# A transformer block on eight cores: weight preparation spread evenly over both attention stages, per-group value loads, a full-length exp buffer, and a compiler option for weight loads

## The chip, the cores and the metric

The kernel runs on all 8 cores of one Trainium2 chip. The metric is the device time of one execution in microseconds (us), that of the slowest core. No data passes between the cores.

## The reference

Four sequences of 4096 tokens with 2048 features go through one layer: attention with 16 query heads and 4 key/value groups of width 128, causal, and a feed-forward part whose weights are replaced by their signs. In short:

```python
xn = layernorm(x)
q = xn @ Wq + bq; k = xn @ Wk + bk; v = xn @ Wv + bv        # 16, 4 and 4 heads of 128
x = x + softmax(causal(q @ k.T / sqrt(128))) @ v
xq = activation_quant(rms_norm(layernorm(x)))               # rounded to 8-bit steps
x = x + (silu(xq @ sign(W_g).T) * (xq @ sign(W_u).T)) @ sign(W_d).T   # width 8192
```

## The kernel before, in words

Two cores share a sequence. Each computes keys and values of all 32 tiles of 128 tokens, and queries, attention and the feed-forward part of every second tile (16 tiles). Instructions are recorded by `p.op`, which turns the named reads and writes into semaphore waits; each engine runs its instructions in the order in which they are recorded. So the order of the Python code is the order on each engine.

**Stage 1** (the loop over `t`, 32 turns). A tile of x is loaded by SP into `xst` and normalized by DVE and ACT (`ln_chain`). TensorE (PE) transposes it into `xtr` (`transpose16`, line 277), DVE copies it to `xln_fm` (line 281), and 32 matmuls of 512 columns against `Wkv_sb` (line 374) give keys and values in `kvA` or `kvB`. The keys are transposed (`ktr`, line 384) and stay in SBUF as `Kd`; the values go to DRAM (`v_scr`).

**Stage 2** (the loop over `j`, 16 turns, with 2j + 2 key tiles in turn j). The head of a turn is the transposes of line 277 and 256 matmuls against `Wq_sb` (line 449), from which ACT makes `Qg`. Then come four groups `g`. For each pair of key tiles there are two score matmuls (line 507), one exp on ACT into `etb` (line 513), and for each tile and head one matmul of `etb` with the values `v_sb` (`o_ps`, line 484) and one with a column of ones (`den_ps`, line 489). Both matmuls have the same stationary operand, a 128 x 128 piece of `etb`. The `v_sb` loads (line 470) are two for each turn, each with the values of two groups. At the end of a turn ACT issues the store of the result to DRAM (`x_scr<-x1sb`, line 544); SP has queued by then, behind the last group, the next `xst` and `msk` loads and, after them, the `v_sb` loads of the next turn.

**Weight preparation** runs inside both stages. The feed-forward weights come as f32; they must be turned into signs and transposed, and lie in DRAM as `swg_scr`, `swu_scr`, `swd_scr`. The work is cut into 192 preps (64 of `w_g`, 64 of `w_u`, 64 of `w_d`), each of 128 x 2048 elements. One prep is: a load with a cast by POOL (`prep_issue`, line 301, into one of three `wst` buffers), twice eight PE transposes (`wtr`, line 311) each followed by a Sign on ACT (`wtg`, line 316), and a store by POOL (line 320). There is one `wtr` and one `wtg`, so the first Sign of a prep waits until the store of the prep before has landed. `drain_prep(k)` runs k preps in a row, and keeps one load ahead:

```python
while state["issued"] < min(n_prep, state["done"] + 2):
    prep_issue(state["issued"])
```

Below, the preps of one `drain_prep` call are called a burst. Stage 1 calls `drain_prep(2)` in turns 1 to 31 (62 preps). Stage 2 calls `drain_prep(12)` after each turn until all are done: 12 after each of turns 0 to 9, 10 after turn 10, none after turns 11 to 15. A burst stands in the PE order between the last matmuls of a turn and the transposes (line 277) of the next. `Wq_sb` is loaded between the stages by POOL, behind the last store of stage 1.

**Stage 3** is the feed-forward part: 4 groups of 512 tokens, each with line 647 (gate and up, 64 turns of 2 x 16 matmuls) and line 670 (down, 16 turns of 64 matmuls). It begins behind a barrier.

Of the kernel before, what the change touches and what calls it, by code (L numbers as in the profile page):

```python
# [167 lines left out]
def build_program(cfg: Cfg):  # L168
    nc = bass.Bass("TRN2", target_bir_lowering=False)
    NT, NO, EC, H, G, HT, DT, GT, NG = (cfg.NT, cfg.NO, cfg.EC, cfg.H,  # L170
                                        cfg.G, cfg.HT, cfg.DT, cfg.GT, cfg.NG)
    E, FH = cfg.E, cfg.FH
# [11 lines left out]
    d_wd = nc.dram_tensor("w_d", [E, FH], F32, kind="ExternalInput").ap()  # L184
# [13 lines left out]
    p = Prog(nc)  # L198
# [27 lines left out]
    xln_tm = [SB(f"xln_tm{i}", [128, E], BF16) for i in range(2)]  # L226
    xln_fm = [SB(f"xln_fm{i}", [128, E], BF16) for i in range(2)]
    Kd = [SB(f"Kd{g}", [128, NT * 128], BF16) for g in range(G)]
    wst = [SB(f"wst{i}", [128, E], BF16) for i in range(3)]
    wtg = SB("wtg0", [128, E], BF16)  # L230
    sb_savedB = (nc.sbuf_base, nc.sbuf_top)
    Wkv_sb = SB("Wkv_sb", [128, EC, 2 * G * 128], BF16)
# [64 lines left out]

    def prep_issue(k):
        src_ap, scr_ap, ncol, scr_key = prep_srcs[k]
        wb = k % len(wst)  # L300
        p.op("G", lambda g, wb=wb, ncol=ncol, src_ap=src_ap: g.dma_start(
                out=wst[wb][:, 0:ncol], in_=src_ap),
             writes=[("wst", wb)], dma_q="dG")

    def prep_compute(k):
        src_ap, scr_ap, ncol, scr_key = prep_srcs[k]
        wb = k % len(wst)
# [16 lines left out]
    PW = E  # L324
# [5 lines left out]
    PWD = min(PW, FH)  # L330
    for dt in range(DT):
        for hcg in range(FH // PWD):
            prep_srcs.append((
                d_wd[128 * dt:128 * dt + 128, PWD * hcg:PWD * (hcg + 1)],
                d_sd[dt][:, PWD * hcg:PWD * (hcg + 1)], PWD,
                ("dsd", dt, hcg)))
    n_prep = len(prep_srcs)
    state = {"issued": 0, "done": 0}
# [13 lines left out]
    x_t = d_x.rearrange("(n p) e -> n p e", p=128)  # L352

# [7 lines left out]
    for t in range(NT):  # L361
# [77 lines left out]
    for j in range(NO):  # L439
# [24 lines left out]
            ph2_head(j + 1)  # L464

        for g in range(G):
            vb = g // 2
            ob = g % 2
            if g % 2 == 0:
                p.op("Y", lambda y, g=g, vb=vb, nkt=nkt: y.dma_start(  # L470
                        out=v_sb[vb][:, 0:256 * nkt].rearrange(
                            "p (n d) -> p n d", d=256),
                        in_=d_vs[0:nkt, :, 256 * (g // 2):256 * (g // 2) + 256]
                            .transpose([1, 0, 2])),
                     reads=[("dvs", kt) for kt in range(nkt)],
                     writes=[("vsb", vb)], dma_q="dY")

            def pv(te, kt, g=g, vb=vb, ob=ob, nkt=nkt):
                out = []
                st = kt == 0  # L480
                sp = kt == nkt - 1
                kr = kt % 8
                for h in range(4):
                    out.append(te.matmul(  # L484
                        o_ps[ob][:, 128 * h:128 * h + 128],
                        etb[:, 512 * kr + 128 * h:512 * kr + 128 * h + 128],
                        v_sb[vb][:, 256 * kt + 128 * (g % 2):256 * kt + 128 * (g % 2) + 128],
                        start=(st and h == 0), stop=(sp and h == 3)))
                    out.append(te.matmul(  # L489
                        den_ps[:, 4 * g + h:4 * g + h + 1],  # L490
                        etb[:, 512 * kr + 128 * h:512 * kr + 128 * h + 128],
                        onesb[:, 0:1],
                        start=(st and h == 0), stop=(sp and h == 3)))
                return out

            def emit_pv(kt, pv=pv, vb=vb, ob=ob):
                p.op("T", lambda te, kt=kt, pv=pv: pv(te, kt),
                     reads=[("et", kt % 8), ("vsb", vb), ("onesb",)],
                     writes=K_ops[ob] + K_den, waw_free=True)

# [82 lines left out]
    for grp in range(NG):  # L583
# [174 lines left out]
```

How the kernel before makes its waits and increments, by code:

```python
            def emit_engine(ename, engobj):  # L137
                water = dict.fromkeys(sems, 0)
                for rec in by_eng[ename]:
                    for pr in rec.deps:
                        s, v = pr.sem_val
                        if water[s] < v:
                            engobj.wait_ge(sems[s], v)
                            water[s] = v
                    th = throttle.get(rec.idx)
                    if th is not None and water[th[0]] < th[1]:
                        engobj.wait_ge(sems[th[0]], th[1])
                        water[th[0]] = th[1]
                    insts = rec.emit(engobj)
                    if rec.sem_val is not None:
                        s, v = rec.sem_val
                        last = insts[-1] if isinstance(insts, (list, tuple)) else insts
                        last.then_inc(sems[s], 16 if rec.dma_q else 1)
                for q, owner in (("dY", "Y"), ("dA", "S"), ("dG", "G")):
                    if owner == ename:
                        for i in range(self.NPOOL):
                            if totals[(q, i)] > 0 and water[(q, i)] < totals[(q, i)]:
                                engobj.wait_ge(sems[(q, i)], totals[(q, i)])
```

## Time and profile before

| what | value |
|---|---|
| median of the runs shown | 7065.08 us (7064.02 to 7066.14, 2 runs) |
| the profiled execution | 6678.38 us |
| its span on the slowest core | 6676.6 us (all cores 6644.5 to 6676.6 us) |
| mean granted TensorE clock, slowest core | 0.826 |
| PE matmul, busy | 4451.5 us, 67% |
| PE weight loads, busy | 2444.1 us, 37%, 31,680 loads |
| ACT, busy | 1400.5 us, 21% |
| DVE, busy | 922.5 us, 14% |
| matmuls of line 484 and of line 489 | 4352 each |

The profile shows one execution on its slowest core. Its own time is 6678.38 us, of which 1.8 us lie around the span. It is 387 us below the median of the runs. Shares are of the span; an engine's busy time is an average over stages that have different limits, so the stages have to be read one by one.

### The profile page before, as it was taken

To read this page: it belongs to the slowest core of one execution; us is meant where nothing else is said; L and a number is where in the kernel's file an instruction comes from. 1 tells how busy PE (TensorE), PEld (TensorE's weight loads), DVE (VectorE), ACT (ScalarE), POOL (GpSimd) and SP (SyncE) were. 2 spreads that over 40 slices of the span, in tenths; PEclk is the share of its full clock that TensorE was granted. 3 is DMA by queue.
4 is the path that set the end of the run, shared out by engine and by line. 5 is a ranking of instruction groups with operands and counts; after the bars stand their busy time and mean duration, and the time that the engine had idled before them with its cause. 6 is when DMAs were issued, how large, how long until landed. Compare 5 with 4: busy or idle time off the path is not lost.

```text
span 6676.6 us, 80880 instructions; the slowest of 8 cores (6644.5 to 6676.6 us)
## 1 busy us (share of the span) xinstructions
PE 4451.5 (67%) x31229; PEld 2444.1 (37%) x31680; DVE 922.5 (14%) x1744; ACT 1400.5 (21%) x1751; POOL 223.2 (3%) x420
## 2 busy tenths in 40 slices
PE   4555434444444544777388893888956889758889
PEld 2333233333333433555133342333423334323334
DVE  2222201000000000110400004100022000130000
ACT  1222123333334443566100001000001000010000
POOL 1000100000000000000000000000000000000000
PEclk8777656666667766999599996999978999879999
DMA  6555654544444344211133341333422334323344
GB/s 145 138 138 138 141 112 95 127 110 111 103 98 97 79 94 90 58 55 38 55 135 133 136 171 61 122 135 134 168 92 98 135 133 156 128 70 133 133 145 158
DMA packets 242017, 766.92 MB, mean 115 GB/s; under 512 B 20208, under 2 KB 94064, under 8 KB 223216
## 3 DMA queue, kind: packets, MB, share of 16 engines
q10 hardware_dynamic: 89856, 423.66, 17.7%
q0 software_dynamic: 59904, 213.94, 15.2%
q1 hardware_dynamic: 91888, 124.12, 6.0%
q8 instruction: 266, 4.36, 0.3%
q14 instruction: 103, 0.84, 0.0%
HBM read 736.48 MB, written 138.41 MB: 131 GB/s over the span
## 4 chain that ended last, share of the span: by engine, by line
PE 47%; DMA 25%; ACT 13%; issue 8%; DVE 6%; ACTq 1%; DVEq 0%; POOLq 0%; POOL 0%; SPq 0%
PE g_ps L647 14%; DMA swg<-swg_scr 14%; PE d_ps L670 7%; PE x1tr L670 7%; ACT wtg L316 5%; ACT etb L513 5%; DMA swd_scr<-wtg 4%; PE q_ps L449 4%; PE o_ps L484 4%; DMA swg_scr<-wtg 3%; PE wtr L311 3%; PE s L507 3%; PE kvA L374 2%; PE kvB L374 2%; DMA swu_scr<-wtg 1%
## 5 line engine op out<-in xcount | busy, mean ns | idle before, releaser
L647 PE MATMUL g_ps<-xqf,swg 128*128 128x512 bf16 x4016 | 929.8, 382 | 234.4 <-DMA swg<-swg_scr 222.6
L311 PE MATMUL wtr<-sb_identb,wst 128*128 128x128 bf16 x3072 | 352.5, 286 | 992.2 <-ACT wtg L316 825.4
L647 PE MATMUL u_ps<-xqf,swu 128*128 128x512 bf16 x4012 | 919.4, 379 | 4.4
L647 PEld LDWEIGHTS g_ps<-xqf,swg 128*128 128x128 bf16 x4096 | 385.1, 98 | 778.2 <-issue 360.9
L311 PEld LDWEIGHTS wtr<-sb_identb,wst 128*128 128x128 bf16 x3072 | 268.0, 128 | 1067.0 <-issue 1066.7
L513 ACT ACTIVATE etb<-s,sb_c 128x1024 bf16<-128x1024 f32 x544 | 594.8, 1113 | 248.1 <-PE s L507 242.2
L316 ACT ACTIVATE wtg<-wtr 128x1024 bf16<-128x1024 bf16 x384 | 393.8, 1025 | 976.7 <-DMA swd_scr<-wtg 309.4
L484 PE MATMUL o_ps<-v_sb,etb 128*128 128x128 bf16 x4352 | 448.4, 221 | 212.8 <-ACT etb L513 137.6
L647 PEld LDWEIGHTS u_ps<-xqf,swu 128*128 128x128 bf16 x4096 | 400.8, 98 | 483.3
L655 ACT ACTIVATE g_sb<-g_ps 128x512 bf16<-128x512 f32 x256 | 152.9, 597 | 1851.8 <-PE g_ps L647 1851.8
L484 PEld LDWEIGHTS o_ps<-v_sb,etb 128*128 128x128 bf16 x4352 | 384.6, 100 | 410.9 <-issue 405.9
L670 PE MATMUL d_ps<-pgrp,swd 128*128 128x512 bf16 x2004 | 452.7, 384 | 26.1 <-DMA swd<-swd_scr 23.1
L670 PE MATMUL x1tr<-pgrp,swd 128*128 128x512 bf16 x2008 | 445.1, 379 | 2.1
L658 DVE TENSOR_TENSOR pgrp<-u_ps,g_sb 128x512 bf16<-128x512 f32 x256 | 177.0, 691 | 1869.5 <-PE u_ps L647 1869.5
L489 PE MATMUL den_ps<-sb_onesb,etb 128*128 128x1 bf16 x4352 | 418.5, 168 | 0.0
L489 PEld LDWEIGHTS den_ps<-sb_onesb,etb 128*128 128x128 bf16 x4352 | 370.9, 97 | 13.7 <-issue 8.4
L507 PE MATMUL s<-Qg,Kd 128*128 128x512 bf16 x916 | 301.1, 408 | 93.0 <-ACT Qg L458 73.9
L449 PE MATMUL q_ps<-xln_fm,Wq_sb 128*128 128x128 bf16 x4096 | 255.8, 230 | 79.3 <-DMA Wq_sb<-wq_in 52.3
L670 PEld LDWEIGHTS d_ps<-pgrp,swd 128*128 128x128 bf16 x2048 | 202.2, 99 | 272.1 <-issue 36.5
L670 PEld LDWEIGHTS x1tr<-pgrp,swd 128*128 128x128 bf16 x2048 | 200.3, 98 | 241.8
L449 PEld LDWEIGHTS q_ps<-xln_fm,Wq_sb 128*128 128x128 bf16 x4096 | 253.3, 104 | 83.0 <-issue 83.0
L626 PE MATMUL xqtr<-sb_identb,xq_tm 128*128 128x128 bf16 x256 | 29.8, 308 | 362.0 <-DVE xq_tm L623 362.0
(64 smaller groups left out, 2053.6 us busy)
## 6 DMA issues: line engine op xcount, KB each, us to landing
swg<-swg_scr ACTq DMA_DIRECT2D x256, 512.0 KB, 3.6
swu<-swu_scr ACTq DMA_DIRECT2D x256, 512.0 KB, 4.5
swd<-swd_scr ACTq DMA_DIRECT2D x64, 2048.0 KB, 8.4
xst<-x_full SPq DMA_DIRECT2D x32, 1024.0 KB, 5.2
wst<-w_g POOLq DMA_DIRECT2D x64, 512.0 KB, 6.7
wst<-w_u POOLq DMA_DIRECT2D x64, 512.0 KB, 6.4
swg_scr<-wtg POOLq DMA_DIRECT2D x64, 512.0 KB, 2.9
swu_scr<-wtg POOLq DMA_DIRECT2D x64, 512.0 KB, 3.0
```

What stands on the lines that cost most here:

```text
L311: p.op("T", lambda t, h0=h0, hn=hn, wb=wb: [t.transpose(wtr[:, 128 * c:128 * c + 128], wst[wb][:, 128 * (h0 + c):128 * (h0 + c) + 128], id ...
L316: p.op("S", lambda s, h0=h0, hn=hn: s.activation(wtg[:, 128 * h0:128 * (h0 + hn)], wtr[:, 0:128 * hn], AF.Sign), reads=K_wtr, writes=[("wt ...
L374: out.append(te.matmul(kv[:, 512 * half:512 * half + 512], xln_fm[b][:, 128 * c:128 * c + 128], Wkv_sb[:, c, 512 * half:512 * half + 512], ...
L449: out.append(te.matmul(q_ps[h // 4][:, 128 * (h % 4):128 * (h % 4) + 128], Wq_sb[:, c, 128 * h:128 * h + 128], xln_fm[b][:, 128 * c:128 * ...
L484: out.append(te.matmul(o_ps[ob][:, 128 * h:128 * h + 128], etb[:, 512 * kr + 128 * h:512 * kr + 128 * h + 128], v_sb[vb][:, 256 * kt + 128 ...
L489: out.append(te.matmul(den_ps[:, 4 * g + h:4 * g + h + 1], etb[:, 512 * kr + 128 * h:512 * kr + 128 * h + 128], onesb[:, 0:1], start=(st a ...
L507: half=half: te.matmul(s2[s2b][:, 512 * half:512 * half + 512], Kd[g][:, 128 * kt:128 * kt + 128], Qg[:, g, :], start=True, stop=True),
L513: p.op("S", lambda s, k0=k0, s2b=s2b: s.activation(etb[:, 512 * (k0 % 8):512 * (k0 % 8) + 1024], s2[s2b][:], AF.Exp, bias=c127[:, 3:4]), r ...
L647: return [te.matmul(pp[:, 0:NTOK], wt[:, 128 * c:128 * c + 128], xqf[:, NTOK * c:NTOK * c + NTOK], start=(c == 0), stop=(c == EC - 1)) for ...
L655: p.op("S", lambda s, hb=hb: s.activation(g_sb[:, 0:NTOK], g_ps[hb][:, 0:NTOK], AF.Silu), reads=K_gps[hb], writes=[("g_sb",)])
L658: p.op("V", lambda v, ht=ht, hb=hb: v.tensor_tensor(pgrp[:, NTOK * ht:NTOK * ht + NTOK], u_ps[hb][:, 0:NTOK], g_sb[:, 0:NTOK], ALU.mult), ...
L670: p.op("T", lambda te, dt=dt, db=db: [te.matmul(d_ps[db][:, 0:NTOK], swd_t[db][:, 128 * hc:128 * hc + 128], pgrp[:, NTOK * hc:NTOK * hc + ...
```

## The change

Five edits, which all lie in front of stage 3:

1. Every turn of stage 1 from 1 to 31, and every turn of stage 2, now runs `per` preps, where `per` is 192 divided by 32 + 16 - 2 and rounded up, that is 5. So stage 1 runs 155 preps. Stage 2 runs the other 37: 5 after each of turns 0 to 6, 2 after turn 7, none after turns 8 to 15.
2. `wst` has two buffers in place of three.
3. `v_sb` is loaded once for each group, 128 columns wide, four loads for each turn; a contiguous piece in DRAM is 256 bytes in place of 512. The buffers alternate by group (`g % 2`, before `g // 2`).
4. `etb` has a slot for each of the 32 key tiles in place of a ring of 8.
The rest of the difference gives the same values under other names (the pieces of `w_d` are still 2048 wide).

```diff
+if not getattr(_bu, "_ldw_patched", False):
+    _orig_run_command = _bu.run_command
+
+    def _run_command(argv, **kwargs):
+        argv = ["--enable-ldw-opt=true" if a == "--enable-ldw-opt=false" else a
+                for a in argv]
+        return _orig_run_command(argv, **kwargs)
...
-    wst = [SB(f"wst{i}", [128, E], BF16) for i in range(3)]
+    wst = [SB(f"wst{i}", [128, E], BF16) for i in range(2)]
...
-    per1 = max(1, (2 * n_prep // 5) // max(1, NT - 1))
-    per2 = -(-(n_prep) // max(1, NO))
+    per = -(-n_prep // (NT + NO - 2)) if (NT + NO) > 2 else n_prep
...
         if t >= 1:
-            drain_prep(per1)
+            drain_prep(per)
...
-    etb = SB("etb", [128, 8 * 512], BF16)
-    v_sb = [SB(f"v_sb{i}", [128, NT * 256], BF16) for i in range(2)]
+    etb = SB("etb", [128, NT * 512], BF16)
+    v_sb = [SB(f"v_sb{i}", [128, NT * 128], BF16) for i in range(2)]
...
-            vb = g // 2
+            vb = g % 2
...
-            if g % 2 == 0:
-                p.op("Y", lambda y, g=g, vb=vb, nkt=nkt: y.dma_start(
-                        out=v_sb[vb][:, 0:256 * nkt].rearrange(
-                            "p (n d) -> p n d", d=256),
...
+            p.op("Y", lambda y, g=g, vb=vb, nkt=nkt: y.dma_start(
+                    out=v_sb[vb][:, 0:128 * nkt].rearrange(
+                        "p (n d) -> p n d", d=128),
...
-        drain_prep(per2)
+        drain_prep(per)
```

On PE, in stage 1, one turn stands so before (`xtr` the transposes of x, `kvB` and `kvA` keys and values, `ktr` the transposes of the keys, `wtr` those of the preps, 16 for each prep):

```order
L277 MATMUL xtr<-sb_identb,xln_tm 128x128 x16
L374 MATMUL kvB<-Wkv_sb,xln_fm 128x512 x32
L384 MATMUL ktr<-sb_identb,ktm 128x128 x4
L311 MATMUL wtr<-sb_identb,wst 128x128 x32
L277 MATMUL xtr<-sb_identb,xln_tm 128x128 x16
L374 MATMUL kvA<-Wkv_sb,xln_fm 128x512 x32
```

and so in the changed kernel, whose lines are numbered some 10 to 12 higher:

```order
L289 MATMUL xtr<-sb_identb,xln_tm 128x128 x16
L384 MATMUL kvB<-Wkv_sb,xln_fm 128x512 x32
L394 MATMUL ktr<-sb_identb,ktm 128x128 x4
L323 MATMUL wtr<-sb_identb,wst 128x128 x80
L289 MATMUL xtr<-sb_identb,xln_tm 128x128 x16
L384 MATMUL kvA<-Wkv_sb,xln_fm 128x512 x32
```

The row of `wtr` has grown from 32 transposes (2 preps) to 80 (5 preps) in each of 31 turns; nothing else moved there.

On PE, at the end of turn 8 of stage 2, before (`o_ps` and `den_ps` the last matmuls of the turn, `q_ps` the queries of the next):

```order
L484 MATMUL o_ps<-v_sb,etb 128x128
L489 MATMUL den_ps<-sb_onesb,etb 128x1
L311 MATMUL wtr<-sb_identb,wst 128x128 x192
L277 MATMUL xtr<-sb_identb,xln_tm 128x128 x16
L449 MATMUL q_ps<-xln_fm,Wq_sb 128x128 x256
```

and in the changed kernel:

```order
L491 MATMUL o_ps<-v_sb,etb 128x128
L496 MATMUL den_ps<-sb_onesb,etb 128x1
L289 MATMUL xtr<-sb_identb,xln_tm 128x128 x16
L459 MATMUL q_ps<-xln_fm,Wq_sb 128x128 x256
```

The 12 preps between the two turns are gone there, and the head of the next turn follows at once.

On SP, the loads of turn 8 and of the turn behind it, before (`v_sb` with the shape partitions x key tiles x columns):

```order
L432 DMA xst<-x_own 128x2048
L434 DMA msk<-mask_tab 128x1024
L470 DMA v_sb<-v_scr 128x18x256 x2
L432 DMA xst<-x_own 128x2048
L434 DMA msk<-mask_tab 128x1024
L470 DMA v_sb<-v_scr 128x20x256 x2
```

and in the changed kernel:

```order
L442 DMA xst<-x_own 128x2048
L444 DMA msk<-mask_tab 128x1024
L479 DMA v_sb<-v_scr 128x18x128 x4
L442 DMA xst<-x_own 128x2048
L444 DMA msk<-mask_tab 128x1024
L479 DMA v_sb<-v_scr 128x20x128 x4
```

Two loads have become four of half the width; the order of SP's queue is otherwise the same.

## Rows read from the trace of the kernel before

**Rows 1.** The page, 40 equal slices of the span: granted TensorE clock and DMA.
```profile
PEclk8777656666667766999599996999978999879999
DMA  6555654544444344211133341333422334323344
```
**Rows 2.** Windows of the stages; columns as the first row names them.
```profile
core 0: us, PE busy (x) PEld busy (x) DVE busy (x) ACT busy (x) POOL busy (x), PEclk, DMA share, GB/s
0.00:797.08 797.08, 446.59 (x2625) 247.56 (x2657) 198.46 (x295) 190.48 (x319) 76.71 (x146) 0.74 0.58 139
797.08:873.26 76.18, 18.83 (x272) 18.56 (x274) 4.11 (x8) 4.48 (x17) 8.97 (x17) 0.59 0.74 125
873.26:3179.90 2306.64, 1192.82 (x15780) 918.38 (x15951) 210.07 (x562) 966.07 (x1087) 137.51 (x258) 0.73 0.38 91
3179.90:6676.60 3496.70, 2793.22 (x12552) 1259.64 (x12800) 509.87 (x880) 239.50 (x328) 0.00 (x0) 0.92 0.35 125
```
**Rows 3.** Windows of the 31 bursts of stage 1: a typical one, the sum.
```profile
305.72:315.57 9.85, 2.74 (x35) 2.22 (x33) 0.00 (x0) 4.11 (x7) 1.06 (x2) 0.74 0.42 102
...
sum 309.68, PE 87.57 PEld 71.04 DVE 4.08 ACT 128.56 POOL 34.43; mean PE 2.82 PEld 2.29 DVE 0.13 ACT 4.15 POOL 1.11
```
**Rows 4.** Timeline, ACT in that burst of stage 1: start, us, what.
```profile
306.98 1.04 ACT L316 ACTIVATE wtg<-wtr 128x1024 bf16<-128x1024 bf16 x1
...
313.60 1.02 ACT L316 ACTIVATE wtg<-wtr 128x1024 bf16<-128x1024 bf16 x1 [3.65 <-DMA swg_scr<-wtg]
```
**Rows 5.** Windows of the 11 bursts of stage 2: the last, the sum.
```profile
2517.74:2618.31 100.57, 19.62 (x165) 15.21 (x162) 1.31 (x5) 19.46 (x19) 9.06 (x17) 0.51 0.69 144
sum 1029.85, PE 256.55 PEld 198.33 DVE 14.39 ACT 255.02 POOL 126.32; mean PE 23.32 PEld 18.03 DVE 1.31 ACT 23.18 POOL 11.48
```
**Rows 6.** Timeline, ACT in the second burst of stage 2.
```profile
1026.64 1.02 ACT L316 ACTIVATE wtg<-wtr 128x1024 bf16<-128x1024 bf16 x1 [3.82 <-DVE x1sb L536]
...
1039.82 1.02 ACT L316 ACTIVATE wtg<-wtr 128x1024 bf16<-128x1024 bf16 x1 [9.82 <-DMA swg_scr<-wtg]
...
1046.87 1.02 ACT L316 ACTIVATE wtg<-wtr 128x1024 bf16<-128x1024 bf16 x1 [3.69 <-DMA swu_scr<-wtg]
...
1113.21 1.02 ACT L316 ACTIVATE wtg<-wtr 128x1024 bf16<-128x1024 bf16 x1 [4.97 <-DMA swg_scr<-wtg]
```
**Rows 7.** Windows, first five preps of seven bursts, first two of the eighth.
```profile
890.73:927.81 37.08, 9.91 (x83) 7.71 (x80) 1.31 (x5) 9.22 (x9) 4.26 (x8) 0.50 0.74 186
...
1961.69:1982.20 20.51, 3.20 (x36) 2.43 (x33) 1.31 (x5) 3.07 (x3) 1.07 (x2) 0.60 0.87 220
sum 301.59, PE 70.58 PEld 54.72 DVE 10.47 ACT 68.04 POOL 30.90; mean PE 8.82 PEld 6.84 DVE 1.31 ACT 8.51 POOL 3.86
```
**Rows 8.** Windows: two heads (after burst, without), groups of turns 0, 1, 15.
```profile
2422.92:2447.54 24.62, 18.17 (x275) 17.89 (x275) 3.87 (x6) 5.89 (x18) 1.07 (x2) 0.85 0.20 45
2717.28:2741.49 24.21, 16.94 (x276) 16.75 (x275) 5.18 (x11) 4.86 (x17) 0.00 (x0) 0.91 0.87 234
873.26:890.73 17.47, 7.69 (x71) 4.70 (x72) 8.24 (x24) 5.74 (x5) 0.00 (x0) 0.50 0.00 1
1004.11:1024.37 20.26, 13.59 (x143) 8.70 (x144) 8.47 (x25) 10.72 (x11) 0.00 (x0) 0.67 0.00 1
...
3073.01:3179.90 106.89, 76.33 (x1132) 51.53 (x1151) 8.27 (x28) 70.62 (x64) 0.00 (x0) 0.92 0.07 26
```
**Rows 9.** DMA issues of line 470: count, KB each, us to landing.
```profile
v_sb<-v_scr SPq DMA_DIRECT2D x2, 2048.0 KB, 13.1
...
v_sb<-v_scr SPq DMA_DIRECT2D x2, 256.0 KB, 11.0
```
**Rows 10.** Windows inside the keys and values of a turn of stage 1.
```profile
319.34:329.39 10.05, 9.21 (x32) 3.60 (x31) 4.29 (x8) 0.89 (x2) 0.00 (x0) 0.76 0.72 183
...
319.00:324.00 5.00, 4.66 (x11) 1.74 (x13) 3.97 (x7) 0.30 (x1) 0.00 (x1) 0.50 0.90 181
324.00:329.00 5.00, 4.55 (x21) 1.90 (x19) 0.27 (x1) 0.35 (x1) 0.00 (x0) 0.99 0.63 215
```
**Rows 11.** Timeline, PE in turn 14: starts of the pair of matmuls.
```profile
2999.97 0.22 PE L484 MATMUL o_ps<-v_sb,etb 128*128 128x128 bf16 x1
...
3000.02 0.16 PE L489 MATMUL den_ps<-sb_onesb,etb 128*128 128x1 bf16 x1
...
3000.05 0.22 PE L484 MATMUL o_ps<-v_sb,etb 128*128 128x128 bf16 x1
```

More of the change, by code:

```diff
@@ L4 @@
 import concourse.mybir as mybir
+import concourse.bass_utils as _bu
 from concourse.bass_utils import run_bass_kernel_spmd
+if not getattr(_bu, "_ldw_patched", False):
[4 more added lines that the diff above has]
+        return _orig_run_command(argv, **kwargs)
+    _bu.run_command = _run_command
+    _bu._ldw_patched = True
 F32 = mybir.dt.float32
@@ L299, in prep_issue @@
         src_ap, scr_ap, ncol, scr_key = prep_srcs[k]
-        wb = k % len(wst)
+        wb = k % 2
         p.op("G", lambda g, wb=wb, ncol=ncol, src_ap=src_ap: g.dma_start(
@@ L306, in prep_compute @@
         src_ap, scr_ap, ncol, scr_key = prep_srcs[k]
-        wb = k % len(wst)
+        wb = k % 2
         nb = ncol // 128
@@ L322, in prep_compute @@
              reads=[("wtg",)], writes=[scr_key], dma_q="dG")
-    PW = E
     for ht in range(HT):
@@ L329, in build_program @@
                           ("dsu", ht)))
-    PWD = min(PW, FH)
+    ncol_d = min(E, FH)
     for dt in range(DT):
-        for hcg in range(FH // PWD):
+        for hcg in range(max(1, FH // ncol_d)):
             prep_srcs.append((
-                d_wd[128 * dt:128 * dt + 128, PWD * hcg:PWD * (hcg + 1)],
-                d_sd[dt][:, PWD * hcg:PWD * (hcg + 1)], PWD,
+                d_wd[128 * dt:128 * dt + 128, ncol_d * hcg:ncol_d * (hcg + 1)],
+                d_sd[dt][:, ncol_d * hcg:ncol_d * (hcg + 1)], ncol_d,
                 ("dsd", dt, hcg)))
@@ L466, in build_program @@
         for g in range(G):
-            vb = g // 2
+            vb = g % 2
             ob = g % 2
-            if g % 2 == 0:
-                p.op("Y", lambda y, g=g, vb=vb, nkt=nkt: y.dma_start(
-                        out=v_sb[vb][:, 0:256 * nkt].rearrange(
-                            "p (n d) -> p n d", d=256),
[L473 to L476, printed above, removed]
+            p.op("Y", lambda y, g=g, vb=vb, nkt=nkt: y.dma_start(
+                    out=v_sb[vb][:, 0:128 * nkt].rearrange(
+                        "p (n d) -> p n d", d=128),
+                    in_=d_vs[0:nkt, :, 128 * g:128 * g + 128].transpose([1, 0, 2])),
+                 reads=[("dvs", kt) for kt in range(nkt)],
+                 writes=[("vsb", vb)], dma_q="dY")
             def pv(te, kt, g=g, vb=vb, ob=ob, nkt=nkt):
@@ L481, in pv @@
                 sp = kt == nkt - 1
-                kr = kt % 8
                 for h in range(4):
@@ L485, in pv @@
                         o_ps[ob][:, 128 * h:128 * h + 128],
-                        etb[:, 512 * kr + 128 * h:512 * kr + 128 * h + 128],
-                        v_sb[vb][:, 256 * kt + 128 * (g % 2):256 * kt + 128 * (g % 2) + 128],
+                        etb[:, 512 * kt + 128 * h:512 * kt + 128 * h + 128],
+                        v_sb[vb][:, 128 * kt:128 * kt + 128],
                         start=(st and h == 0), stop=(sp and h == 3)))
@@ L490, in pv @@
                         den_ps[:, 4 * g + h:4 * g + h + 1],
-                        etb[:, 512 * kr + 128 * h:512 * kr + 128 * h + 128],
+                        etb[:, 512 * kt + 128 * h:512 * kt + 128 * h + 128],
                         onesb[:, 0:1],
@@ L497, in emit_pv @@
                 p.op("T", lambda te, kt=kt, pv=pv: pv(te, kt),
-                     reads=[("et", kt % 8), ("vsb", vb), ("onesb",)],
+                     reads=[("et", kt), ("vsb", vb), ("onesb",)],
                      writes=K_ops[ob] + K_den, waw_free=True)
@@ L513, in build_program @@
                 p.op("S", lambda s, k0=k0, s2b=s2b: s.activation(
-                        etb[:, 512 * (k0 % 8):512 * (k0 % 8) + 1024], s2[s2b][:],
+                        etb[:, 512 * k0:512 * k0 + 1024], s2[s2b][:],
                         AF.Exp, bias=c127[:, 3:4]),
                      reads=K_s2[s2b] + [("c127",)],
-                     writes=[("et", k0 % 8), ("et", (k0 + 1) % 8)])
+                     writes=[("et", k0), ("et", k0 + 1)])
                 if pp == npair - 1:
@@ L521, in build_program @@
                         p.op("V", lambda v, kt=kt, w=half, b=b: v.tensor_tensor(
-                                etb[:, 512 * (kt % 8):512 * (kt % 8) + 512],
-                                etb[:, 512 * (kt % 8):512 * (kt % 8) + 512],
+                                etb[:, 512 * kt:512 * kt + 512],
+                                etb[:, 512 * kt:512 * kt + 512],
                                 msk[b][:, 512 * w:512 * w + 512], ALU.mult),
-                             reads=[("et", kt % 8), ("msk", b)],
-                             writes=[("et", kt % 8)])
+                             reads=[("et", kt), ("msk", b)], writes=[("et", kt)])
                 if pp >= 1:
@@ L667, in build_program @@
                     out=swd_t[db][:], in_=d_sd[dt]),
-                 reads=[("dsd", dt, h) for h in range(FH // min(1024, FH))],
+                 reads=[("dsd", dt, h) for h in range(max(1, FH // ncol_d))],
                  writes=[("swd", db)], dma_q="dA")
```

## The prediction

> **What bounds the kernel now.** I read the 40 slices first [rows 1]. The granted clock is 6 to 8 tenths in the first 16 slices and mostly 9 from there on, and the DMA row is high where the clock is low. So the kernel is not one thing. The windows of the stages say how much each part is [rows 2]: 797 us for stage 1, 76 us for the step between the stages (the `Wq_sb` load), 2307 us for stage 2, and 3497 us for stage 3. No edit touches stage 3, and it starts behind a barrier, so its 3497 us stay. All that can move is in the first 3180 us.
>
> There PE runs in order, so a burst is dead time for the other work: the next turn's transposes are queued behind it. The 31 bursts of stage 1 take 309.7 us for 62 preps, 5.0 us each [rows 3]. The 11 bursts of stage 2 take 1029.9 us for 130 preps, 7.9 us each [rows 5]. In both, PE works less than a third of the time (88 of 310 us, 257 of 1030 us), and POOL and ACT no more. What sets the pace is a ring: Sign, transposes, Sign, store, landing, next Sign, since there is one `wtg`. ACT's rows show it. In stage 1 the first Sign of the second prep starts 6.62 us after that of the first (306.98 to 313.60) and waited 3.65 us for the store [rows 4]. In stage 2 the step is 7.05 us (1039.82 to 1046.87, waiting 3.69 us), but the first one is 13.18 us (1026.64 to 1039.82), of which 9.82 us is the wait for the store [rows 6]. At that moment the store of `x1sb` and the loads of `xst`, `msk` and `v_sb` for the next turns are under way as well.
>
> **Edit 1, where the preps stand.** It removes no prep. It moves 93 of them (155 less 62) from stage 2 to stage 1, and both places are on the path. So the gain is only the difference in what a prep costs.
>
> Stage 1 gets three more preps in each of 31 bursts. They cost one ring step each. From the second to the last prep of the burst in [rows 6] ten steps take 73.39 us (1039.82 to 1113.21), 7.34 us each, a little more than the clean 7.05, because a step here and there is longer. I take 7.34: 93 x 7.34 = +683 us. The lower end is 6.62 [rows 4], which gives +616; the upper end is the mean of a stage 2 prep, 7.92 [rows 5], which gives +737.
>
> Stage 2 loses all of its 1029.9 us and gets back 37 preps: five in seven bursts, two in one. What these cost can be read from the same bursts, cut off behind the fifth prep (for the eighth behind the second): 301.6 us in all, 37.1 us for the first, 20.5 us for the last [rows 7]. So the gain is 1029.9 - 301.6 = 728 us, 7.83 us for each prep moved. It is more than 7.34 because three whole bursts go, and with each its long first wait; the last burst of before takes 100.6 us for only 10 preps [rows 5]. Turns 8 to 10 then run without a burst. Would their heads get slower, since the loads have less time to land? The head after a burst takes 24.6 us and that of a turn without one 24.2 us, although DMA is 87% busy in it [rows 8]. So nothing is late there, and I cost it at 0.
>
> Edit 1 together: -728 + 683 = -45 us.
>
> **The clock in stage 1.** Behind a burst the keys and values begin at half clock: 1.2 GHz (0.50) from 319 to 324 us, then 2.4 GHz (0.99) [rows 10]. A burst of five keeps PE nearly idle for longer. The cost of this is bounded by 0 and by 32 matmuls at half speed throughout: 11 of them take about 5 us [rows 10], so 32 take 13.7 us in place of 10.05, that is +3.6 us x 31 = +112 us. I take +5: after bursts of 12 preps the head of stage 2 is as long as without a burst [rows 8], so the length of a burst says little about how long PE stays slow behind it. The Trainium skill ("TensorE: Matmul & The Clock Gate", "HAM oscillation — how this bites in real kernels") says that waiting gaps in every iteration make each next one start cold. The trace agrees, but each turn already starts cold before the change; by that rule nothing is added.
>
> **Edit 2, two `wst` buffers.** The load of prep k + 1 stands on POOL behind the store of prep k - 1, which waits for the Signs that come after the transposes that read the buffer. So with two buffers the load finds its buffer free, as with three: 0 us. If I have this wrong, a load (in the shadow of the ring now) would be late by at most a few us a prep; I give it no chance of its own.
>
> **Edit 3, the `v_sb` loads.** Bytes stay the same, pieces are half as long. The first two loads of a turn are issued where both were before, at the end of the turn before, but move half the bytes; this helps the contended first step a little (I take 0, at best one or two us for each of 8 bursts). The loads of groups 2 and 3 are new in their place: they wait until groups 0 and 1 have released the buffer, and must land within one group. In turn 15 a group has 106.89 / 4 = 26.7 us [rows 8], and 2 MB landed in 13.1 us [rows 9]; the new 1 MB load has as many pieces, so even if a piece of half the size costs the same, it is in time. In the short turns a group has 4.4 us (turn 0) and 5.1 us (turn 1) [rows 8], while the 256 KB load of turn 1 took 11.0 us [rows 9]; that one, though, flew beside the `xst` load and the preps, and the new one flies when DMA is at 0.00 [rows 8]. Bounds: 0, and (11.0 - 5.1) = 6 us for two groups in five short turns = +60 us. I take 0, since the rows nearest in kind are windows with idle DMA.
> The Trainium skill ("DMA: Bandwidth & Descriptors", "Specifications") asks for transfers of at least 512 B for full rate; these now have 256 B. By it a load would take as long as before for half the bytes, 13.1 us in turn 15, and still be hidden there.
>
> **Edit 4, `etb`.** A score pair is limited by the two PSUM buffers and by PE's order, long before a ring of 8 slots: 0 us.
>
> **Edit 5, the option.** It would drop a weight load where the stationary operand stays the same: one in each pair of lines 484 and 489, 4352 in all. But the wrapper lives only in the process that runs the Python file, and the recorded program is compiled apart from it; I expect the loads to stay: 0 us. If they go, the pair of matmuls, 80 ns now, of which the second takes 30 ns (3000.02 to 3000.05) [rows 11], could lose at most 30 ns x 4352 = 131 us. ACT's exp is busy for 966 us of stage 2 [rows 2] and would soon bind, so I take a third: -45 us.
>
> **The sum.** -45 + 5 = -40 us. Against the profiled execution: 6678.38 - 40 = 6638 us. The median of the runs shown is 387 us above the profiled time; the moved waits are DMA round trips and not matmuls, so I carry the 40 us over as they are: 7065 - 40 = 7025 us, -0.6%. A measurement of this kernel tells about 2% (141 us) from no change, so this is "no change".
>
> **The rivals.**
> - *The preps cost the same in both stages* (7.8 to 7.9 us each, edit 1 gains nothing): for it speaks that stage 1 now has five loads and five stores of preps beside the x load in a row; against it the 6.62 us step there [rows 4]. 93 x 7.87 = 732, so +4 us, and with the clock's 5: 7065 + 9 = 7074 us.
> - *The clock stays low in stage 1*, which ends on the other side: with bursts of about 31 us in front of it, the whole of the 32 matmuls runs at 1.2 GHz. -45 + 112 = +67 us, 7132 us. It turns slower once a turn of stage 1 loses more than 45 / 31 = 1.5 us. Against it: the heads behind bursts of 12 [rows 8].
> - *The short value loads are late*: groups 2 and 3 of the early turns wait for `v_sb`. -40 + 60 = +20 us, 7085 us.
> - *The option does take effect*: -40 - 45 = -85 us, 6980 us; the lowest by these bounds is -171 us, 6894 us.
>
> **How the numbers follow.** My forecast has 0.62, equal prep cost 0.12, low clock 0.10, late value loads 0.09, the option 0.07. The forecast's own bounds are -112 (6.62 us a step) and +14 (7.92 us). The range goes up to the low clock's case less a few us, 7125, and down to 6950, which leaves out only the lower half of the option's case. Faster by over 2% needs the option at its largest, 0.04. Slower by over 2% needs the clock and the loads both at their upper ends, +132 us and a bit more: 0.04. The rest, 0.92, is within 2%.
>
> **What would show it right or wrong.** In the changed profile: a burst of stage 1 near 9.9 + 3 x 7.3 = 32 us, a turn near 46 us, and the end of stage 1 near 797 + 683 = 1480 us. Stage 2 from there without the heavy slices: 2307 - 728 = 1578 us. Stage 3 still 3497 us. If the clock rival holds, the 0.50 part behind a burst is longer than 5 us; if the load rival holds, PE or ACT wait for `v_sb` in turns 0 to 5; if the option works, there are 4352 or more weight loads fewer than 31,680. I am wrong in kind if a prep in stage 1 costs more than 7.9 us or if stage 3 moves.

## The result

The ratio of the times is 0.988, 95% interval 0.985 to 0.991: the changed kernel is 1.2% faster. By the bound of 2% this is "no change", but it is clear of noise, and about twice the 0.6% that was forecast. The medians are 6747.34 us (11 runs, 6604.06 to 7049.31) after and 6905.92 us (10 runs, 6684.25 to 7091.26) before. Both kernels also have longer executions (6 of the 11 after, 8 of the 10 before), in which some cores show a lower granted clock, in stage 3 above all (3772 us at 0.81 on core 0 and 3481 us at 0.92 on core 4 in the profile of e2_loads); the ratio leaves these out and compares 6604 to 6626 us with 6684 to 6702 us, a difference of about 79 us.

| | before | after |
|---|---|---|
| profiled execution | 6678.38 us | 6639.25 us |
| span, slowest core | 6676.6 us | 6637.7 us |
| span, median of die 0 and of die 1 | 6653.0, 6651.5 us | 6594.2, 6624.1 us |
| PE weight loads | 31,680 | 31,680 |

The profiled execution is 39 us shorter, which is nearly the 40 us of the forecast, and this agreement is an accident. The slowest core after is core 5, on the slower die; the slowest before is core 0. On core 0 alone the difference is 84.7 us, on the mean of the eight cores 46 us, so core 0 is not the typical core. I read core 0 in both from here on, since it was the core of the rows shown before, and give the other cores where they differ.

The windows of the stages after, core 0 (stage 1; the step to the first attention matmul; stage 2; stage 3), which answer to [rows 2]:

```profile
core 0: us, PE busy (x) PEld busy (x) DVE busy (x) ACT busy (x) POOL busy (x), PEclk, DMA share, GB/s
0.00:1448.17 1448.17, 617.20 (x4114) 391.52 (x4146) 198.47 (x295) 380.48 (x505) 175.12 (x332) 0.63 0.61 144
1448.17:1525.32 77.15, 19.03 (x272) 18.76 (x274) 4.11 (x8) 4.41 (x17) 8.96 (x17) 0.59 0.73 123
1525.32:3111.43 1586.11, 1018.19 (x14292) 780.00 (x14463) 210.04 (x562) 775.82 (x901) 38.30 (x72) 0.81 0.30 71
3111.43:6591.90 3480.47, 2787.52 (x12552) 1258.33 (x12800) 509.95 (x880) 239.48 (x328) 0.00 (x0) 0.92 0.35 125
```

Stage 1 became 651 us longer, stage 2 720.5 us shorter, stage 3 16 us shorter, the step between is 1 us longer. Stage 3 is untouched by the change: over the 8 cores its median is 3479 us before and 3475 us after, and core 0 had the longest of before (3497 us). Most of those 16 us are the spread between the cores of one execution. Stage 2 became 663 to 720 us shorter on the eight cores, 696 us on average.

The bursts after, on core 0. First those of stage 1 (the second, and the sum of 31), which answer to [rows 3]:

```profile
108.58:139.44 30.86, 9.10 (x83) 7.14 (x81) 0.00 (x0) 10.24 (x13) 4.26 (x8) 0.57 0.60 146
...
sum 985.74, PE 281.50 PEld 220.78 DVE 4.09 ACT 318.59 POOL 133.34; mean PE 9.08 PEld 7.12 DVE 0.13 ACT 10.28 POOL 4.30
```

Then those of stage 2 (the third, the seventh, and the sum of 8), which answer to [rows 7]:

```profile
1718.08:1760.32 42.24, 9.51 (x85) 7.46 (x82) 1.31 (x5) 9.21 (x9) 4.25 (x8) 0.53 0.71 163
...
2145.67:2183.91 38.24, 9.50 (x84) 7.45 (x82) 1.31 (x5) 9.21 (x9) 4.25 (x8) 0.52 0.80 193
...
sum 295.45, PE 70.37 PEld 55.34 DVE 10.47 ACT 67.52 POOL 30.32; mean PE 8.80 PEld 6.92 DVE 1.31 ACT 8.44 POOL 3.79
```

Stage 1 pays 985.7 - 309.7 = 676 us for 93 preps, 7.27 us each (664 to 681 us on the eight cores). Stage 2 saves 1029.9 - 295.5 = 734 us (671 to 734 us on the eight cores). ACT's rows in one burst of stage 1 show the same ring as before, with the same store wait of 3.6 to 3.7 us:

```profile
379.30 1.04 ACT L328 ACTIVATE wtg<-wtr 128x1024 bf16<-128x1024 bf16 x1
...
385.95 1.02 ACT L328 ACTIVATE wtg<-wtr 128x1024 bf16<-128x1024 bf16 x1 [3.69 <-DMA swu_scr<-wtg]
...
392.95 1.02 ACT L328 ACTIVATE wtg<-wtr 128x1024 bf16<-128x1024 bf16 x1 [3.64 <-DMA swg_scr<-wtg]
...
399.93 1.02 ACT L328 ACTIVATE wtg<-wtr 128x1024 bf16<-128x1024 bf16 x1 [3.62 <-DMA swu_scr<-wtg]
...
406.89 1.02 ACT L328 ACTIVATE wtg<-wtr 128x1024 bf16<-128x1024 bf16 x1 [3.61 <-DMA swg_scr<-wtg]
```

The steps are 6.65, 7.00, 6.98 and 6.96 us.

What stage 1 gave back elsewhere is in the windows of the keys and values, the sections of 32 matmuls behind the transposes of x. Here are two of the 30 sections that follow a burst, after, and the sum of 30; columns as above:

```profile
100.65:108.34 7.69, 6.85 (x31) 2.96 (x31) 4.46 (x8) 0.89 (x2) 0.00 (x0) 1.00 0.82 186
143.21:152.78 9.57, 8.73 (x31) 3.41 (x31) 4.29 (x8) 0.89 (x2) 0.00 (x0) 0.80 0.72 183
...
sum 277.42, PE 252.27 PEld 100.66 DVE 125.35 ACT 26.48 POOL 0.00; mean PE 8.41 PEld 3.36 DVE 4.18 ACT 0.88 POOL 0.00
```

And the same view of before, two of 30 and the sum:

```profile
104.86:114.63 9.77, 8.93 (x31) 3.46 (x31) 4.29 (x8) 0.89 (x2) 0.00 (x0) 0.79 0.73 186
...
749.45:759.48 10.03, 9.19 (x31) 3.58 (x31) 4.29 (x8) 0.89 (x2) 0.00 (x0) 0.76 0.87 227
sum 299.57, PE 274.42 PEld 106.20 DVE 124.71 ACT 26.48 POOL 0.54; mean PE 9.15 PEld 3.54 DVE 4.16 ACT 0.88 POOL 0.02
```

They cost 22 us less in all, 9.25 us each in place of 9.99 (6 to 22 us less on the eight cores, 16 us on average). The PEclk column says why: after, the granted clock of a section is anything from 0.78 to 1.00, before it is 0.76 to 0.80 in every turn.

The `v_sb` loads after (count, KB each, median us to landing), the longest and those of turn 1, which answer to [rows 9]:

```profile
v_sb<-v_scr SPq DMA_DIRECT2D x4, 1024.0 KB, 8.0
...
v_sb<-v_scr SPq DMA_DIRECT2D x4, 128.0 KB, 6.6
```

Half the bytes land in 8.0 us in place of 13.1, and in 6.6 in place of 11.0. No engine waits for `v_sb` in the changed kernel.

The counts of the page (core 5) show that edit 5 did nothing here, the weight loads are all there:

```profile
PE 4481.4 (68%) x31680; PEld 2446.2 (37%) x31680; DVE 922.9 (14%) x1744; ACT 1400.9 (21%) x1751; POOL 223.0 (3%) x420
```

### The profile page after: what moved, and what is told of

Read it like the earlier page. It is cut to its first block, busy times and chain, and to the rows that moved or that the text cites. A ratio compares the mean times of both kernels' runs of the same rounds, so it can differ in the third digit from the quotient of the medians.

```text
span 6637.7 us, 81531 instructions; the slowest of 8 cores (6584.6 to 6637.7 us)
## 1 busy us (share of the span) xinstructions
PE 4481.4 (68%) x31680; PEld 2446.2 (37%) x31680; DVE 922.9 (14%) x1744; ACT 1400.9 (21%) x1751; POOL 223.0 (3%) x420
## 4 chain that ended last, share of the span: by engine, by line
PE 48%; DMA 25%; ACT 13%; issue 7%; DVE 6%; ACTq 1%; DVEq 0%; POOLq 0%; POOL 0%; SPq 0%
PE g_ps L653 14%; DMA swg<-swg_scr 14%; PE d_ps L676 7%; PE x1tr L676 7%; ACT wtg L328 5%; ACT etb L520 5%; PE o_ps L491 4%; DMA swd_scr<-wtg 4%; PE q_ps L459 4%; PE s L514 3%; PE wtr L323 3%; DMA swu_scr<-wtg 2%; DMA swg_scr<-wtg 2%; PE kvA L384 2%; PE kvB L384 2%
## 5 line engine op out<-in xcount | busy, mean ns | idle before, releaser
L514 PE MATMUL s<-Qg,Kd 128*128 128x512 bf16 x1088 | 349.9, 416 | 73.5 <-ACT Qg L468 68.9
```

Of the source, the lines that this page charges most:

```text
L514: half=half: te.matmul(s2[s2b][:, 512 * half:512 * half + 512], Kd[g][:, 128 * kt:128 * kt + 128], Qg[:, g, :], start=True, stop=True),
```

## The experiments

Ratios are to the kernel before on the same chip. A ratio without an interval is that of the shortest executions, of which there were few. The kernel before alone gave 6650 to 6688 us on one chip, 0.6% apart, so such a ratio is rough and I lean on the stages of the cores. For a stage I give the range or the median over the cores; "stage 2" is counted from the first query matmul to the first matmul of stage 3: 2312 to 2329 us before (median 2319), 1608 to 1656 us in the changed kernel (median 1617).

**Edit 1 alone (e1_sched)**

```diff
-    per1 = max(1, (2 * n_prep // 5) // max(1, NT - 1))
-    per2 = -(-(n_prep) // max(1, NO))
+    per1 = per2 = -(-n_prep // (NT + NO - 2))
```

> The kernel before with edit 1 alone: five preps in every turn of both stages, three wst buffers, two wide v_sb loads for each turn, the ring of 8 exp slots. Theory A (the schedule is the whole change): 0.988 of the time before, as the changed kernel; keys and values of a stage 1 turn near 9.4 us behind its burst, as there; bursts of stage 2 some 300 to 340 us in all. Rival B (the half-width v_sb loads take load off the first wait of the bursts and carry part of the gain): 0.992 or more, and the bursts of stage 2 are some 30 us longer in all than in the changed kernel.

Measured: fastest 6593.8 us against 6670.8 us, 0.988. Stage 2 took 1590 to 1612 us, its bursts 304 us on core 0 (295 us in the changed kernel), 301 us on core 5 and 317 us on core 6 (343 and 327 us there). Keys and values behind a burst took 8.9 to 9.4 us. The schedule is the change. Theory A holds; rival B's half-width loads show no gain here.

**Edits 2 to 5 with the old schedule (e2_loads)**

```diff
-    per = -(-n_prep // (NT + NO - 2)) if (NT + NO) > 2 else n_prep
+    per1 = max(1, (2 * n_prep // 5) // max(1, NT - 1))
+    per2 = -(-(n_prep) // max(1, NO))
```

> The changed kernel with the old schedule (2 preps in a turn of stage 1, 12 in stage 2), so edits 2 to 5 alone. Theory A: 1.000, at most 1.002, since the value loads with 256-byte pieces cost the attention groups a few us and gain nothing. Rival B: 0.995 or less, from shorter first waits in 11 bursts.

Measured: fastest 6624.1 us against 6670.8 us, 0.993, one execution each. The profile is read on cores 4 to 7: stage 2 took 2282 to 2293 us, some 28 us less than before (2312 to 2319 us on these cores). The gain is in the bursts. Core 4's, first, last and the sum of 11, answer to [rows 5]:

```profile
892.26:982.32 90.06, 24.07 (x196) 18.61 (x193) 1.31 (x5) 23.56 (x23) 11.70 (x22) 0.50 0.65 156
...
2494.42:2575.65 81.23, 19.63 (x165) 15.21 (x162) 1.31 (x5) 19.46 (x19) 9.04 (x17) 0.51 0.68 159
sum 982.73, PE 256.22 PEld 197.97 DVE 14.40 ACT 255.09 POOL 126.09; mean PE 23.29 PEld 18.00 DVE 1.31 ACT 23.19 POOL 11.46
```

983 us here and 983 to 995 us on the four cores, in place of 1012 to 1031 us on the cores of before. Attention took 915 to 923 us, about the 911 to 922 us of before. So rival B is right under the old schedule, and theory A, which expected nothing, is wrong there.

**Edit 3 alone (v_half)**, to say which of the edits that was:

```diff
-            vb = g // 2
+            vb = g % 2
...
-            if g % 2 == 0:
-                p.op("Y", lambda y, g=g, vb=vb, nkt=nkt: y.dma_start(
-                        out=v_sb[vb][:, 0:256 * nkt].rearrange(
+            if True:
+                p.op("Y", lambda y, g=g, vb=vb, nkt=nkt: y.dma_start(
+                        out=v_sb[vb][:, 0:128 * nkt].rearrange(
```

> The kernel before with edit 3 alone (four half-width v_sb loads for each turn). If they are what took about 28 us off stage 2 in the run of edits 2 to 4: stage 2 near 2290 us, bursts near 985 us, attention within 5 us of 915 us. If the exp buffer or the wst buffers did it: stage 2 near 2318 us, bursts near 1020 us.

Measured: 6949 and 7019 us, with a granted clock of 0.81 in stage 3 on cores 2 to 5, so the times say nothing and only stages 1 and 2 are read. Cores 2 to 5 had the granted clock of before in stages 1 and 2 (0.74, and 0.72 to 0.73): stage 2 took 2285 to 2297 us, its bursts 990 to 995 us, attention 912 to 925 us. On the other four cores the clock in stage 2 was lower (0.66 on core 0) and attention took 954 to 962 us, but the bursts still took 983 to 999 us. So edit 3 alone gives about 29 us in 11 bursts, all of the 28 us. The buffers of `etb` and `wst` were not tried apart from each other; nothing is left for them to explain. By steps between first Signs, averaged over bursts and cores, the gain is mostly in the second step of a burst: 9.8 us before and 8.0 here. The first step went from 13.4 to 13.0 us, the later ones from 7.40 to 7.34 us.

**Six preps in a turn (e3_six)**: the changed kernel with `per = 6`.

> The changed kernel with six preps in a turn: 186 in stage 1, 6 behind turn 0 of stage 2, none later. Theory A (a prep costs 7.1 us in stage 1 wherever it stands in a burst, a burst of stage 2 costs 12 us extra): 31 preps more at 7.1 us = +220 us, bursts of stage 2 from about 320 to 45 us = -275 us, so -55 us against the changed kernel, 0.980 of the kernel before. Rival (long bursts in stage 1 get dearer): no gain over the changed kernel, 0.988 or more, and a burst of six over 40 us.

Measured: fastest 6566.8 us, 0.984. The bursts of stage 1, first and sum of 31 on core 0, and the one of stage 2:

```profile
68.40:106.56 38.16, 11.13 (x99) 8.71 (x97) 0.00 (x0) 12.30 (x15) 5.32 (x10) 0.56 0.61 142
...
sum 1222.24, PE 343.80 PEld 268.30 DVE 4.03 ACT 382.45 POOL 166.63; mean PE 11.09 PEld 8.65 DVE 0.13 ACT 12.34 POOL 5.38
...
1783.05:1826.73 43.68, 11.94 (x99) 9.32 (x97) 1.31 (x5) 11.26 (x11) 4.80 (x9) 0.50 0.64 168
```

31 more preps in stage 1 cost 1222 - 986 = 236 us, 7.6 us each, a little over the 7.1 expected. Stage 2 took 1331 to 1342 us, 275 us less than with five on core 0. The gain over five in a turn is about half of the 55 us expected: 27 us against edit 1 alone on the same chip (6593.8 us), and 34 us by the first two stages of core 0 against the changed kernel. A burst of six took 39.4 us on average.

**No prep in stage 1 (e4_none1)**

```diff
-    per1 = max(1, (2 * n_prep // 5) // max(1, NT - 1))
-    per2 = -(-(n_prep) // max(1, NO))
+    per1, per2 = 0, 12
```

> The kernel before with no prep in stage 1 and 12 behind each turn of stage 2. Waits alone: stage 1 loses 310 us of bursts, stage 2 gains 62 preps at 8 us = 496 us, so +186 us, 1.028. If a burst also costs clock in the turn behind it (keys and values 7.9 us and transposes 2.7 us without a burst, as in turn 1, against 10.0 and 3.8 us): another 31 x 3.2 = 99 us go, so +87 us, 1.013.

Measured: fastest 6742.8 us against 6670.8 us, 1.011: the second line of the expectation, not the first. The time from the start to the first query matmul fell from 850 to 465 us on core 4, 385 us, where its bursts alone were 311 us. Two of the 30 sections of keys and values on core 4, and their sum (309 us before on this core), show the difference:

```profile
68.36:76.43 8.07, 7.07 (x33) 3.06 (x34) 4.69 (x8) 0.89 (x2) 0.00 (x0) 1.00 0.23 61
79.19:88.85 9.66, 8.65 (x33) 3.45 (x33) 4.70 (x8) 0.89 (x2) 0.00 (x0) 0.83 0.35 103
...
sum 258.22, PE 227.76 PEld 95.47 DVE 136.91 ACT 26.45 POOL 0.00; mean PE 7.59 PEld 3.18 DVE 4.56 ACT 0.88 POOL 0.00
```

At full clock a section takes 8.1 us, and 20 of the 30 run so; the other ten have a granted clock of 0.83 or 0.84, without any burst in front.

**Three preps in a turn of stage 1 (v_three, then v_three_b)**: `per1 = 3`, the rest as before. It asks whether the shorter keys and values of the changed kernel come from the length of the burst.

> The kernel before with three preps in a turn of stage 1, 12 in stage 2. Keys and values behind a burst took 10.0 us with two preps in every turn, 9.4 us on average with five. If a burst of any length leaves the clock low and only the moment of its rise varies: 9.2 to 9.8 us here with a spread from 7.9 to 10.5. If longer pauses cost more clock: 10.0 us or more here and the 9.4 us of five is of another cause. Stage 1 + 31 x 7.1 - 15 = +205 us, stage 2 -250 us.

Measured: on cores 0, 1, 6 and 7 the turn without a burst took 9.6 us too, where 7.9 to 8.1 is usual, so they can't be read. On cores 2 to 5 it took 7.9 to 8.1 us, and there the sections behind a burst took 9.5 to 9.7 us on average: the first branch. The second try:

> Three preps in a turn of stage 1 once more, since in the first run the clock was held below 2.4 GHz even in the turn without a burst (keys and values 9.6 us there, not 7.9). Readable only if that turn takes 7.9 to 8.1 us again. If only the moment of the clock's rise varies: 9.2 to 9.8 us on average over the turns behind a burst. If longer pauses cost more clock: 10.0 us or more.

Measured: the turn without a burst took 7.9 to 8.1 us on all cores, so all can be read. Stage 1 took 216 us more and stage 2 255 us less than before (expected +205 and -250). Core 0, the first of 30 sections and the sum:

```profile
88.46:97.79 9.33, 8.49 (x31) 3.34 (x31) 4.28 (x8) 0.89 (x2) 0.00 (x0) 0.82 0.74 169
...
sum 283.03, PE 257.88 PEld 101.76 DVE 124.69 ACT 26.51 POOL 0.54; mean PE 8.60 PEld 3.39 DVE 4.16 ACT 0.88 POOL 0.02
```

9.43 us a section, nearer to five preps (9.25) than to two (9.99). The mean over the eight cores is 9.91 us with two preps, 9.56 with three and 9.40 with five; over all 32 sections the cores give 303 to 327 us with two, 294 to 318 us with three and 287 to 309 us with five. So a pause of 18 us costs no more clock than one of 10. With two preps the turn has nearly the same length each time, 23.9 us (standard deviation 0.1 us on core 0), and the sections of one core are nearly equal; with three and five the turn varies (0.8 and 1.2 us on core 0), and so do the sections. That the fixed length is the cause is my reading of these three; it wasn't tested by itself.

**What paces a burst: a second wtg (e5_twowtg), deeper loads (e7_deep), both (e6_both)**. All three are edit 1 alone plus:

```diff
-    wtg = SB("wtg0", [128, E], BF16)
+    wtg = [SB(f"wtg{i}", [128, E], BF16) for i in range(2)]
...
-            while state["issued"] < min(n_prep, state["done"] + 2):
+            while state["issued"] < min(n_prep, state["done"] + 3):
```

with the first hunk in e5, the second in e7, both in e6 (and `wtg[k % 2]` where it is used).

> Edit 1 alone plus a second wtg buffer, so that the Sign of a prep no longer waits for the store just before it. If the store's round trip paces a burst (3.7 of 7.05 us), the step falls until the loads pace it: a load lands 6.7 us after its issue and is issued only one prep ahead, which gives about 6.2 us a prep. A burst of five in stage 1 near 25 us in place of 32, some 200 to 270 us less than edit 1 alone. Rival: the DMA queues pace it already (67% busy in the bursts), and the step stays at 7 us: less than 60 us gained.

> Edit 1 alone plus loads issued two preps ahead, with one wtg as before. If the store's round trip alone paces a burst: no change, within 15 us of edit 1 alone. If the loads do their part: a burst of five below 30 us and over 60 us gained.

> The same with loads issued two preps ahead as well (three wst buffers). Then neither a store nor a load is in the ring, and what is left is Sign, transposes, Sign, transposes through one wtr: 2 x 2.33 = 4.7 us a prep. A burst of five near 22 us, about 330 us less than edit 1 alone. Rival (DMA paces it): 0.67 of 7.05 us is 4.7 us of pure transfer for a prep, so with gaps 5.5 to 6 us, a burst near 26 us.

Measured, with 6699.9 us before: e7_deep 6616.2 us, 0.988, no gain over edit 1 alone (0.988; its bursts of stage 1 took 982 to 1001 us, as 987 to 1002 us there). e5_twowtg 6467.9 us, 0.965. e6_both 6223.3 us, 0.929. ACT's rows in one burst of each tell them apart. With the second `wtg` alone (core 0), the second prep starts 4.3 us after the first, the third 7.6 us after the second, and its long wait is for `wtr`:

```profile
543.43 1.04 ACT L317 ACTIVATE wtg<-wtr 128x1024 bf16<-128x1024 bf16 x1
545.37 1.02 ACT L317 ACTIVATE wtg<-wtr 128x1024 bf16<-128x1024 bf16 x1 [0.90 <-PE wtr L312]
547.70 1.02 ACT L317 ACTIVATE wtg<-wtr 128x1024 bf16<-128x1024 bf16 x1 [1.31 <-PE wtr L312]
550.03 1.02 ACT L317 ACTIVATE wtg<-wtr 128x1024 bf16<-128x1024 bf16 x1 [1.31 <-PE wtr L312]
555.34 1.02 ACT L317 ACTIVATE wtg<-wtr 128x1024 bf16<-128x1024 bf16 x1 [4.28 <-PE wtr L312]
```

PE's row says that these transposes waited for the load into `wst`:

```profile
554.18 1.01 PE L312 MATMUL wtr<-sb_identb,wst 128*128 128x128 bf16 x8 [4.30 <-DMA wst<-w_u]
```

With both (core 4) no store is left among ACT's waits in this burst, and most steps are one Sign and one set of transposes, 2.33 us; the next row, not shown, waits 2.05 us for transposes whose load was late:

```profile
545.05 1.02 ACT L317 ACTIVATE wtg<-wtr 128x1024 bf16<-128x1024 bf16 x1 [1.31 <-PE wtr L312]
547.38 1.02 ACT L317 ACTIVATE wtg<-wtr 128x1024 bf16<-128x1024 bf16 x1 [1.30 <-PE wtr L312]
549.71 1.02 ACT L317 ACTIVATE wtg<-wtr 128x1024 bf16<-128x1024 bf16 x1 [1.31 <-PE wtr L312]
552.04 1.02 ACT L317 ACTIVATE wtg<-wtr 128x1024 bf16<-128x1024 bf16 x1 [1.31 <-PE wtr L312]
```

The bursts of stage 1 fall to 689 to 709 us (31 bursts; 709 on core 4, 22.9 us each). The waits of all of stage 1 on core 0 say the same:

| | ACT waits for a store | PE waits for a load into `wst` |
|---|---|---|
| edit 1 alone | 480 us | 193 us |
| and deeper loads (e7_deep) | 485 us | none |
| and a second `wtg` (e5_twowtg) | none | 364 us |
| and both (e6_both) | 27 us | 55 us |

The ring of the prediction is shown: the store's round trip comes first, the load's latency right behind it, and each hides the other. The gain of e5 was 148 us against e7_deep on the same chip and 126 us against edit 1 alone, where 200 to 270 were expected. The step was 6.5 us a prep and not 6.2, and a burst of five has only four such steps (from 7.14 us each), so even 6.2 us would have made a burst of about 28 us and not 25.

**The changed kernel again, beside these (a_again)**

> The changed kernel once more, beside edit 1 alone (ratio 0.989 from its fast runs). If edits 2 to 4 add nothing to edit 1: 0.988 to 0.990, stage 2 near 1600 us. If the half-width loads shorten the bursts of stage 2 here too, as they did in 11 bursts of the old schedule (about 30 us of 1020): 0.985 and less. If they cost the attention groups time: 0.991 or more, with attention 15 us longer than the 912 us of before.

Measured: 6712 us at best, with stage 3 at 3531 to 3589 us on cores 2 to 5, so its time gives no ratio. Stage 2 took 1590 to 1619 us on the eight cores, its bursts 285 to 320 us, attention 912 to 932 us. Edit 1 alone had 1590 to 1612, 298 to 317 and 908 to 919 us. So the first branch is the nearest: edits 2 to 4 add nothing that these runs can show, though a cost of a few us in attention isn't excluded.

**The best version (b1_best)**: e6_both with six preps in a turn.

> Two wtg buffers, loads two preps ahead, and six preps in a turn (186 in stage 1, 6 behind turn 0 of stage 2), with the other edits left out. 31 preps more in stage 1 at 4.7 us = +146 us against five in a turn, bursts of stage 2 from 207 to some 32 us = -175 us: near 6190 us in a fast run, 0.927 of the kernel before. If DMA sets the pace of a longer burst instead (over 5.7 us a prep), it gains nothing over five in a turn (6223 us).

Measured: 0.936, interval 0.921 to 0.952, the shortest execution 6224 us. Faster than both kernels by 5 to 6%, but not faster than five in a turn (6223 us, on another chip). By the medians of the eight cores, 31 more preps in stage 1 cost 174 us (871 - 697, 5.6 us each), and stage 2 gave back 172 us (1328 against 1499 us). With the ring gone a prep costs the same in both places, and there is nothing left to gain by moving it.

## Why the prediction was wrong

It was right that the change is within 2%, that its gain is the difference between what a prep costs in the two stages, and that edits 2, 4 and 5 cost nothing. It was wrong in the time: 7025 us with 6950 to 7125 us around it, while the measured median is 6747 us, 278 us lower. And the gain was twice the one forecast.

1. **"I carry the 40 us over": the base.** This is the step that failed in the time. The 7065 us were the median of two runs. Over ten runs of the same kernel it is 6906 us, from 6684 us up, which is 159 of the 278 us. Of the other 119 us, 39 are the larger gain (79 in place of 40 us), and 80 come from the medians, which take in the longer executions in different shares and so fell by 159 us. The 387 us between the two runs and the profile were a sign that the base was not of the profiled kind, and the range should have taken in the level of the profiled execution. No trace of these two runs is kept.
2. **"+683 us" for stage 1.** 676 us on core 0, 673 us on average. Right to 10 us, and so the rival of equal cost falls: 7.27 us a prep here, 7.9 there.
3. **"-728 us" for stage 2.** -734 us on core 0 but -671 us on core 5, where the same 37 preps took 343 us in place of the 302 that I had cut out of the old bursts; -699 us on average. Dies 0 and 1 differ by some 28 us in this stage in the profiled execution. In the second profile of the changed kernel the average is -720 us, with edit 1 alone -715 us. The term was nearly right; its spread wasn't in it.
4. **"I take +5" for the clock.** This step failed, by its sign. Keys and values became shorter: 317.9 to 294.8 us on core 0 for all 32 sections, -23 us, and -16 us on average over the cores (-21 us with edit 1 alone). I bounded it from below by 0, since I compared a burst of two with a longer one, and a clock that rises late after both. The rows of before showed a rise 5 us into the section [rows 10], the granted clock of the whole section was nearly the same in every turn (0.76 to 0.80), and the one turn without a burst took 7.9 us; a change of the turn's length could move that moment in either direction. The bound below should have been (10.05 - 7.9) x 31 = -67 us.
5. **"I take 0" for the value loads.** They aren't late, as said: the rival falls, no wait for `v_sb` shows. The gain from their smaller share in the first wait of a burst, which I put at one or two us a burst, is 2.7 us a burst under the old schedule (about 29 us in 11), most of it in the second step and not in the first, and isn't seen under the new one.
6. **The heads behind turns 8 to 10** were covered, as expected: 22.3, 24.3 and 22.3 us on core 0, where the heads of before took 24.1 to 24.6 us. Attention took 929 us on core 0 in this execution and 917 us in the second profile; before it was 911 to 922 us.

The means over the eight cores, in us against before:

| term | predicted | profiled execution of the changed kernel | edit 1 alone |
|---|---|---|---|
| bursts of stage 1 | +683 | +673 | +675 |
| keys and values | +5 | -16 | -21 |
| bursts of stage 2 | -728 | -699 | -715 |
| the rest in front of stage 3 | 0 | +2 | -11 |
| stage 3 | 0 | -7 | -7 |
| sum | -40 | -46 | -78 |

The profiled execution (6639 us) is longer than those that the ratio takes in (6604 to 6626 us), and the mean of its cores gained little more than was forecast; edit 1 alone gained the 79 us of the ratio. So one execution of these terms is good to some 30 us, most of it from the bursts of stage 2. The clock's term is wrong in both columns, and it is the largest part of what the forecast lacked: with -16 to -21 us in its place the prediction's sum would have been -61 to -66 us, 0.9 to 1.0%, inside the interval.

Some of the prediction's figures don't fit together, without changing its outcome. Its bounds are -112 us without the clock's 5 us and +14 us with them, and the +132 us for the slow end count the clock twice (5 and 112). In stage 1 ACT was busy for 129 of 310 us, which is more than a third. One of the first 16 slices of the granted clock reads 5 and not 6 to 8.

## What to carry to other kernels

When work that waits is only moved, find what it waits for first. Here the chunk's cost was a DMA round trip between two uses of one staging buffer; moving the chunks gave 1.2%, while a second buffer and one more load in flight gave another 6%. The buffer alone gives 2% and the load alone nothing, because store and load latency stand side by side in the same ring.

A term for a clock that rises during a section needs a bound on both sides: from the section at full clock to the section at half clock.

## What the runs showed of the hardware that I had not expected

- On core 0, with a nearly fixed turn of 23.9 us the section behind the burst had a granted clock of 0.76 to 0.80 in every turn; with turns of about 31 or 45 us it varied between 0.76 and 1.00, and was 0.6 to 0.7 us shorter on average (0.35 to 0.5 us over the eight cores), although PE had been nearly idle for longer.
- `v_sb` loads with pieces of 256 bytes landed half the bytes in 61% of the time of ones with 512: 1 MB in 8.0 us against 2 MB in 13.1 us on core 0, 131 and 160 GB/s by the median landing, fixed latency included.
